# Delta-rule decays of the later units by a running product on VectorE, the copies of Y kept on VectorE

## The diff under test

For units 9 to 31 the decays no longer come from the wide product. In slot 5 three products (`decay_rows`; `ROWS` are the two ranges of rows, `pick` and `since_lhs` 0/1 patterns) lay out or sum the g of all these units, ScalarE takes the exponentials (`exp_rows`), and the rows are stored to memory. One slot ahead of use, three transfers per unit broadcast them to 64 partitions each. VectorE then forms the decays by one scan (multiply, then add the entries of `begin`) over 512 elements, and GpSimd multiplies the lower half of the token columns (`decay_low`). The scanned tile serves both as decays and as their causal form. On VectorE the scan stands behind the Q convolution; the output step now stands within the V0 convolution, the product with the Gram matrix within V1's and, in slots without the inversion's transposes, within K1's. `solve_load` fills the inversion's tile row by row instead of column by column. `Y_BY_ACT` is false: the copies of Y stay at the head of VectorE's slot.

```diff
+                def load_decay(u):
+                    if u == LAG:
+                        e.wait_ge(d_rows, 96)
+                        e.wait_ge(s_between, LAG)
+                    wait(e, s_scan, u - LAG)
+                    some = slice(u * GB, (u + 1) * GB)
+                    for n, p in (("decay_first", slice(0, 64)), ("decay_second", slice(64, 128))):
+                        e.dma_start(token_decay[p, :], scratch[n][some, :].rearrange("b l -> (b l)")[None, :]
+                                    .broadcast_to([64, GB * S])).then_inc(d_token, 16)
+                    if u == LAG:
+                        e.wait_ge(d_begin, 16)
+                    e.dma_start(by_seq(begin[64:128, :])[:, :, 0:S // 2],
+                                scratch["decay_low"][some, :][None, :, :].broadcast_to([64, GB, S // 2])).then_inc(d_token, 16)
...
+                def decay_rows():
+                    e.wait_ge(d_pick, 32)
+                    e.wait_ge(s_gpool, POOL_STEPS)
+                    e.wait_ge(s_ee, ROWS_SLOT)
+                    for lo, hi, at in ROWS:
+                        e.matmul(EB[0:hi - lo, at:at + ROW], decay[:, lo:hi], pick, start=True, stop=True)
+                    e.matmul(EB[:, 2 * ROW:], since_lhs, decay[:, GB * H:], start=True, stop=True).then_inc(s_rowmm, 1)
...
                     out = high_chain if joined(u) else chain
-                    if joined(u):
-                        e.wait_ge(s_ee, min(u + LAG, U))
+                    if u == 0:
+                        e.wait_ge(s_ee, LAG)
...
                     if live(uc) and not y_later:
                         chain_y(uc)
-                    if live(ub):
-                        decays(ub)
                     if live(uc):
...
+                def exp_rows():
+                    e.wait_ge(s_row0, 2)
+                    e.wait_ge(s_rowmm, 1)
+                    for i, (lo, hi, at) in enumerate(ROWS):
+                        for c in (slice(1, S), slice(S + S // 2 + 1, ROW)):
+                            e.activation(rows_of[i][0:hi - lo, c], EB[0:hi - lo, at + c.start:at + c.stop], ACT.Exp).then_inc(s_rows, 1)
+                    e.activation(since[:, GB * H:], EB[:, 2 * ROW:], ACT.Exp).then_inc(s_rows, 1)
...
                     if s in rope_slots:
                         ahead["rsqrt"](0, rope_slots[s])
-                    if live(ub):
-                        exp_between(ub)
+                    if Y_BY_ACT and live(uc) and s <= U:
+                        copy_y(uc)
...
+                def decay_gram(r, u):
                     gram = VC if r == 1 and u < LAG - 1 else GR
                     e.wait_ge(s_gram, 2 * u + r + 1)
                     if r == 0:
-                        e.wait_ge(s_ee, u + 1)
+                        if u < LAG:
+                            e.wait_ge(s_ee, u + 1)
+                        else:
+                            e.wait_ge(s_low, u - LAG + 1)
                         wait(e, s_slo, u - LAG + 1)
                     e.tensor_tensor(four(gE[u % LAG], r).rearrange("p b (l j) -> p b l j", j=NH),
                                     gram[:, :, S:S + T].rearrange("p b (l j) -> p b l j", j=NH),
                                     four(EE[u % 2], r)[:, :, :, None].broadcast_to([128, 4, S, NH]), ALU.mult).then_inc(s_gm, 1)
+
+                def decay_queries(r, u):
+                    gram = VC if r == 1 and u < LAG - 1 else GR
+                    e.wait_ge(s_gram, 2 * u + r + 1)
                     if r == 0:
-                        e.wait_ge(s_eem, u + 1)
+                        if u < LAG:
+                            e.wait_ge(s_eem, u + 1)
                         wait(e, s_wlo, u - LAG + 1)
-                    e.tensor_tensor(four(M[u % LAG], r), gram[:, :, 0:S], four(eem(u), r), ALU.mult).then_inc(s_gm, 1)
+                    e.tensor_tensor(four(M[u % LAG], r), gram[:, :, 0:S], eem(u)[:, 4 * r:4 * r + 4, :], ALU.mult).then_inc(s_gm, 1)
+
+                def scan_decay(u):
+                    e.wait_ge(d_token, 48 * (u - LAG + 1))
+                    wait(e, s_low, u - LAG)
+                    e.tensor_tensor_scan(flat(EE[u % 2]), token_decay[:], begin[:], 0.0, ALU.mult, ALU.add).then_inc(s_scan, 1)
...
-                    e.transpose(X[:, :, c].rearrange("p r c -> p c r"),
+                    e.transpose(X[:, c, :],
...
+                    woven = LAG < s <= U
+                    if live(uc) and s > LAG and not (Y_BY_ACT and woven):
                         copy_y(uc)
                     loading, turning = (solve_at(s, n) if s > LAG else None for n in (5, 8))
...
-                    if live(ub) and ub >= LAG:
+                    if woven:
                         convolve(Q, ub)
+                        scan_decay(ub)
...
-                    if live(uc):
+                    if woven:
+                        conv_step(V0, uc, 1)
+                        if live(uo):
+                            gate_output()
+                        conv_step(V0, uc, 2)
+                        conv_step(V0, uc, 3)
+                    elif live(uc):
                         convolve(V0, uc)
...
-                    if live(uc):
+                    if woven:
+                        conv_step(V1, uc, 1)
+                        conv_step(V1, uc, 2)
+                        decay_gram(0, ub)
+                        conv_step(V1, uc, 3)
+                        decay_queries(0, ub)
+                    elif live(uc):
                         convolve(V1, uc)
...
                         conv_step(K1, ua, 2)
+                        if woven and turning is None and live(ua):
+                            decay_gram(1, ub)
                         conv_step(K1, ua, 3)
+                        if woven and turning is None and live(ua):
+                            decay_queries(1, ub)
...
+                def decay_low(u):
+                    e.wait_ge(s_scan, u - LAG + 1)
+                    e.wait_ge(s_rows, 5)
+                    half = EE[u % 2][:, :, 0:S // 2]
+                    some = slice(u * GB, (u + 1) * GB)
+                    e.tensor_tensor(half, half, since[:, some, None].broadcast_to([128, GB, S // 2]), ALU.mult).then_inc(s_low, 1)
...
+                    if live(ub) and s > LAG:
+                        decay_low(ub)
+                    if live(ub) and s < LAG:
                         decayed_causal(ub)
-                    if live(ua) and s != LAG:
+                    if s < LAG:
...
+    first = key == 0
+    own = first[:, None] & (token[:, None] == u[None, :])
+    pick = np.concatenate([own, own,
+                           first[:, None] & (token[:, None] > u[None, :S // 2]) & (token[:, None] < S // 2)], axis=1).astype(f)
+    since_lhs = (first[:, None] & (token[:, None] >= S // 2) & (token[:, None] <= token[None, :])).astype(f)
+    begin = np.tile(u[None, :] == token[:, None], (1, GB)).astype(f)
```

More of the change, by code:

```diff
@@ L35, in build @@
         ("o", (128, NT, H, TILE)), ("kE", (128, TOK)), ("kO", (128, TOK)), ("kvtok", (128, NT, KVC)),
-        ("w_qn", (QC, XH, KVC)), ("w_uvo", (128, XH // 2, D)))}
+        ("w_qn", (QC, XH, KVC)), ("w_uvo", (128, XH // 2, D)),
+        ("decay_first", (U * GB, S)), ("decay_second", (U * GB, S)), ("decay_low", (U * GB, S // 2)))}
     with ExitStack() as st:
@@ L119 @@
 U = NG * H
+ROW = 2 * S + S // 2
 NS = 4
@@ L130 @@
 TINY = 1e-24
+SCANNED = U - LAG
+ROWS = ((GB * H, 3 * GB * H, 0), (3 * GB * H, U * GB, ROW))
+ROWS_SLOT = 5
+Y_BY_ACT = False
+POOL_STEPS = 3 + 14 + 4
 SOLVE = 13
@@ L148, in delta_phase @@
         EE = [t(f"decayed{i}", [128, GB, S]) for i in range(2)]
-        EEM = t("decayed_causal", [128, GB, S])
-        steps = t("steps", [128, GB, S])
+        begin = t("begin", [128, GB * S])
+        token_decay = t("token_decay", [128, GB * S])
         blob_a = [t(f"kq_weights{i}", [128, BLOB]) for i in range(2)]
@@ L189, in delta_phase @@
         q_sq.update({i: t(f"q_sq{i}", [128, GB, S]) for i in range(2, 7)})
-        between_l = t("between_lhs", [128, T])
-        between_r = t("between_rhs", [128, S])
-        causal = t("causal", [128, S])
+        since = t("since_half", [128, U * GB])
         w_ab = t("w_ab", [128, KD, 3 * H])
@@ L228, in delta_phase @@
         beta = flat(Y)
-        eem = lambda u: Wk if u == LAG - 1 else EEM
+        by_seq = lambda ap: ap.rearrange("p (b l) -> p b l", l=S)
+        EEM, steps = by_seq(begin[:]), by_seq(token_decay[:])
+        eem = lambda u: EE[u % 2][:] if u >= LAG else Wk[:] if u == LAG - 1 else EEM
+        constants = vT[1][:].rearrange("p b l j -> p (b l j)")
+        between_l, between_r, causal = constants[:, 0:T], constants[:, T:T + S], constants[:, T + S:T + 2 * S]
+        Vn4 = flat(Vn).rearrange("p (i c) -> p i c", i=4)
+        rows_of = [Vn4[:, i, 0:ROW] for i in range(2)]
+        pick, since_lhs = Vn4[:, 3, 0:ROW], gate[0][:, 0:2, :].rearrange("p b l -> p (b l)")
         VB, CH = flat(VC[:, 0:2, :]), flat(VC[:, 2:4, :])
@@ L255, in delta_phase @@
```

(88 more changed lines are left out.)

4 lines of the change are left out of this document (1 added, 3 removed).

## The computation

```python
q = _dwconv_silu(x @ Wq.T, conv_q).reshape(B, L, H, DH)
k = _dwconv_silu(x @ Wk.T, conv_k).reshape(B, T, H, DH)       # T = 2 L
v = _dwconv_silu(x @ Wv.T, conv_v).reshape(B, T, H, DH)
beta = jax.nn.sigmoid(x @ Wb.T).reshape(B, T, H) * 2.0
g = -jnp.exp(A_log) * jax.nn.softplus(x @ Wa.T + dt_bias)     # 0 at each token's second key
...
def step(state, inp):
    q_t, k_t, v_t, g_t, b_t = inp
    state = state * jnp.exp(g_t)[..., None, None]
    corr = jnp.einsum('bhk,bhkv->bhv', k_t, state)
    v_new = (v_t - corr) * b_t[..., None]
    state = state + jnp.einsum('bhk,bhv->bhkv', k_t, v_new)
    o_t = jnp.einsum('bhk,bhkv->bhv', q_t, state)
    return (state, o_t)
```

## Where the time went without the edit

| what | value |
| --- | --- |
| time, median of 3 runs | 1164.43 us (1164.43 to 1164.73) |
| span of the profiled execution | 1164.1 us, 28733 instructions |
| PE busy | 1114.7 us (96%) |
| DVE busy | 821.3 us (71%) |
| ACT busy | 703.5 us (60%) |
| POOL busy | 501.4 us (43%) |
| PE busy from 300 to 600 us | 99.63, 99.58 and 99.56 us of each 100 |
| DVE busy in the same stretches | 80.84, 77.55 and 76.91 us |
| PE share of the chain that ended last | 76% |

### Its profile

One profiled execution on the slowest core, in us unless ns is written; L12 is line 12 of the kernel. 1 busy time (PEld: TensorE's weight loads), 2 busy tenths in 40 slices (PEclk: granted clock), 3 DMA queues, 4 the chain that ended last, 5 costly groups with the idle time before them and its releaser, 6 DMA issues.

```text
span 1164.1 us, 28733 instructions
## 1 busy us (share of the span) xinstructions
PE 1114.7 (96%) x11460; PEld 768.8 (66%) x11460; DVE 821.3 (71%) x1452; ACT 703.5 (60%) x1215; POOL 501.4 (43%) x709
## 2 busy tenths in 40 slices
PE   8989799999999999999997899889999999999998
PEld 3444455555555555565554556679999899989987
DVE  5989668868868778778767665676566666565562
ACT  5767477667677676776775866645444444444443
POOL 1659475685684783883975812212000000011000
PEclk9999799999999999999999999999999999999999
DMA  4222234545545555565555642252222221111100
GB/s 124 61 54 69 69 55 78 98 98 73 117 80 75 109 82 94 103 121 123 120 84 145 190 133 75 44 175 49 52 51 52 69 52 47 47 46 48 30 20 10
DMA packets 147284, 93.74 MB, mean 81 GB/s; under 512 B 80688, under 2 KB 130736, under 8 KB 146256
## 3 DMA queue, kind: packets, MB, share of 16 engines
q1 hardware_dynamic: 146000, 91.71, 35.8%
q10 hardware_dynamic: 1152, 0.21, 0.1%
HBM read 54.77 MB, written 14.55 MB: 60 GB/s over the span
## 4 chain that ended last, share of the span: by engine, by line
PE 76%; DVE 10%; POOL 5%; ACT 4%; issue 3%; SPq 1%; DMA 1%; ACTq 0%; DVEq 0%; POOLq 0%
PE proj L535 21%; PE out L1673 5%; PE gram L550 5%; PE turned_v_chain L1673 5%; PE proj L1735 4%; PE turned_v_chain L1747 4%; DVE conv L1143 4%; PE proj L1612 4%; PE gram L1647 2%; PE turned_v_chain L541 2%; PE out L559 2%; POOL inverse L1378 2%; PE decays L566 2%; POOL rank_one L1375 2%; PE turned_v_chain L684 2%
## 5 line engine op out<-in xcount | busy, mean ns | idle before, releaser
L1143 DVE SCALAR_TENSOR_TENSOR conv<-proj,kq_weights,conv 128x504 f32<-128x504 f32 (+2 forms) x261 | 189.8, 732 | 25.8 <-ACT conv L865 19.3
L535 PE MATMUL proj<-xT,vg_weights 128*128 128x512 f32 x384 | 189.8, 618 | 4.8 <-DVE conv L1143 2.0
L1990 POOL TENSOR_TENSOR rope<-rope_part,rope_part 128x512 f32<-128x512 f32 x32 | 42.1, 1336 | 321.5 <-DVE rope_part L1921 321.5
L535 PE MATMUL proj<-xT,kq_weights 128*128 128x512 f32 x348 | 168.7, 610 | 5.4 <-DVE conv L1143 5.1
L1143 DVE SCALAR_TENSOR_TENSOR conv<-proj,vg_weights,conv 128x504 f32<-128x504 f32 (+2 forms) x192 | 140.6, 733 | 39.3 <-ACT conv L865 34.3
L1378 POOL TENSOR_TENSOR inverse<-inverse,rank_one 128x30 f32<-128x30 f32 (+14 forms) x240 | 125.5, 523 | 18.8
L1375 POOL TENSOR_TENSOR rank_one<-inverse 128x30 f32<-128x30 f32 (+14 forms) x240 | 117.2, 488 | 22.2 <-DVE inverse L1187 7.3
L535 PEld LDWEIGHTS proj<-xT,kq_weights 128*128 128x128 f32 x348 | 62.4, 190 | 80.8 <-issue 69.4
L535 PEld LDWEIGHTS proj<-xT,vg_weights 128*128 128x128 f32 x384 | 68.4, 192 | 69.2 <-issue 61.3
L550 PEld LDWEIGHTS gram<-keys_q 128*64 128x64 f32 x896 | 56.8, 136 | 42.5 <-issue 24.9
L865 ACT ACTIVATE conv<-proj,kq_weights 128x512 f32<-128x512 f32 x87 | 59.6, 685 | 41.3 <-PE proj L535 40.9
(11 more groups left out here) (263 smaller groups left out, 2471.8 us busy)
## 6 DMA issues: line engine op xcount, KB each, us to landing
kq_weights<-in_kq_w SPq DMA_DIRECT2D x32, 390.0 KB, 6.9
vg_weights<-in_vg_w SPq DMA_DIRECT2D x32, 390.0 KB, 6.2
o_scratch<-oT SPq DMA_DIRECT2D x32, 256.0 KB, 2.2
o_in<-o_scratch SPq DMA_DIRECT2D x16, 512.0 KB, 4.0
o_rs<-o_rs_quarters SPq DMA_DIRECT2D x88, 64.0 KB, 5.9
diagonal<-gram_decayed SPq DMA_DIRECT2D x128, 32.0 KB, 1.9
inverse<-inverse SPq DMA_DIRECT2D x32, 128.0 KB, 2.8
q_first<-rope SPq DMA_DIRECT2D x128, 32.0 KB, 1.9
```

The source lines that it names most:

```text
L535: mm = e.matmul(bank(c, u)[:], w[:, (k * 3 + c % 3) * 128:(k * 3 + c % 3 + 1) * 128], xT[g][:, k, :], start=(k == 0), stop=(k == KD - 1))
L1143: e.scalar_tensor_tensor(acc(c, u)[:, :, back:], src[:, :, 0:S - back], weights(c, u)[:, j:j + 1], acc(c, u)[:, :, back:], ALU.mult, ALU.a ...
L1990: e.tensor_tensor(turned[half][:].rearrange("p b r q -> p r b q"), parts[2 * half][:], parts[2 * half + 1][:], op).then_inc(s_turned, 1)
```

## Expected

TensorE was taken to bound the kernel where the change acts. Slot savings of 8.6 us, less about 1 us in slot 5, gave 1164.4 - 8 = 1156.5 us, with a range of 1147 to 1164 us.

## Measured

New time over old: 0.9954, so close to no change.

The changed kernel takes 1159.32 us, median of 5 runs (1157.08 to 1161.85), against 1164.43 us (1164.18 to 1164.77) for the kernel before. The ratio is 0.9954, 95% interval 0.9937 to 0.9972: 5.1 us or 0.5% faster. The profiled execution has a span of 1157.2 us, 6.9 us less than the profiled one before. So the 5.1 us of the medians is the figure to go by. The changed kernel spreads over 4.8 us in its five runs here and the old one over 0.6 us (beside the experiments, in 19 runs, over 6.8 us), so single microseconds are read slot by slot from the trace and not from the times.

What follows compares the result with a forecast made beforehand.

Steps and rivals of the forecast that it cites:

- The kernel is faster, by less than the product is worth: Whole kernel: 1164.4 us falls to 1156.5 us, most of the product's gain lost to a wait; faster by over 0.2%: 0.8.
- The product was priced at 1.06 us: TensorE, between the products that start Y and the V0 projection: up to 23 x 1.06 = 24 us leave the engine.
- V1 waits for the Q convolution behind the copies of Y: V1 projection, wanted at 495.2 without the product, begins at about 495.9 us, since the convolution can't come earlier.
- nearly nothing is won: Slots after two wide transposes (2.16 and 2.01 us): VectorE is late already, so nearly nothing is saved.
- 0.36 us won in slots with the small transpose, 0.6 us in the others: V1's start on TensorE: 0.36 us saved per slot, 0.6 us in slots without the small transpose.
- 16 slots win 0.5 us, 6 win 0.1 us, 8.6 us in all: Sum over slots: 16 x 0.5 us and 6 x 0.1 us give 8.6 us saved.
- About 1 us lost in slot 5 to the row products and exponentials: Slot 5: the added row products and exponentials cost about 1 us, taken off the 8.6 us.
- The scan is cheap for TensorE: VectorE's 23 scans, 0.7 to 1.5 us each, lie in idle time behind the Q convolution and cost TensorE little.
- The rival, a VectorE bound kernel at 1171 us: 1.5 us scans and transposes make VectorE bound half the slots, each 0.7 us longer; slower by over 0.2%: 0.1.

## Looking back

### Why the prediction was right, and where it was off

The main cause of the outcome: taking the wide decay product out frees 0.96 us of TensorE in each of 22 slots, 21 us, but the V1 projection two steps further on writes the PSUM bank that the Q convolution still reads, and that convolution on VectorE starts only after the copies of Y, which wait for TensorE's products of this slot. TensorE's waits for a convolution rose from 2.0 to 12.8 us, and its idle time from 135 to 620 us from 4.2 to 17.3 us. With the copies of Y moved to ScalarE and nothing else changed, these waits vanished and the kernel took 1146.2 us, 0.983 of the kernel before's time in the same series of runs (1165.4 us); the changed kernel took 1159.3 us, 0.995 of the kernel before's time in its own series (1164.4 us). With the product put back alone the kernel took 1165.9 us, the time of the kernel before.

- **The kernel is faster, by less than the product is worth.** Forecast 1156.5 us, range 1147 to 1164; measured 1159.3, a gain of 5.1 us instead of 8. Direction and mechanism held. The product was priced at 1.06 us from the chain of waits; V0's start moved by 0.96 us. That price was only an upper bound and did not enter the sum.
- **V1 waits for the Q convolution behind the copies of Y.** Held: it waited 0.31 us in an ordinary slot, 0.56 us where the small transpose of `k_norm` (0.21 us) also stands ahead, 1.22 to 1.28 us after the two wide transposes of the inversion (2.1 and 1.9 us), where the forecast that nearly nothing is won came out at 0.0 us.
- **0.36 us won in slots with the small transpose, 0.6 us in the others.** This term was too large: 0.23 to 0.24 and mostly 0.48 us. I took V1's old start from the chain of waits (496.30 us), where it stands 0.07 us later than on TensorE's timeline (496.23), and let it start the moment the convolution ended, while it starts 0.06 us later. Both together add 0.13 us to a difference of a quarter to half a microsecond.
- **16 slots win 0.5 us, 6 win 0.1 us, 8.6 us in all.** The count was right but for one slot, the sizes were not: 17 slots won 6.6 us, 0.39 us each (six 0.23 to 0.24, nine 0.43 to 0.48, one 0.27, and slot 10, part of which ran at the lower clock, 0.69), and the five after the wide transposes won nothing. Slot 32 began 6.6 us sooner net of what slot 9 had.
- **About 1 us lost in slot 5 to the row products and exponentials.** Not found: slot 9 began at 121.06 to 122.09 us in the five kernels that have them and at 122.10 us in the kernel before. With the product back and all the rest of the change in place the ratio to the kernel before was 0.9999 (0.9982 to 1.0015). So the sum had 2 us too much won and 1 us too much lost, and that these errors partly cancel is luck.
- **The scan is cheap for TensorE.** Held. I bounded it by 0.7 to 1.5 us; it took 1.22 us, and cut to 64 elements (0.28 us) it left the kernel at 1158.2 us with the same 13 us of waits, and slots 11 to 31 at 438.0 us against 438.1. The idle time that takes it in is the one ahead of V1's convolution (1.01 us in the kernel before, 499.95 us, and none in the changed one); ahead of V0's there was none.
- **The rival, a VectorE bound kernel at 1171 us,** did not come. VectorE's busy time from 135 to 620 us rose from 380.6 to 402.4 of 485 us, 83%.

The spread from run to run, 1157.1 to 1161.9 us, need not come from the change. It did not shrink without the transfers (1156.6 to 1162.5 us), and in the same series the kernel before spread as widely: the 14 runs with a mean granted TensorE clock of 0.989 or more took 1164.3 to 1166.7 us, the 5 with 0.984 to 0.987 took 1168.1 to 1171.1 us. In the one long execution with a trace (without the transfers, 1162.0 us) the slots with the scan took as long as ever, and the granted clock from 600 to 700 us was 0.91 instead of 0.98. The clock fell to its lower level of 1.2 GHz three times there, each time during or just behind an idle spell of TensorE of 1.6 to 1.9 us. In the changed kernel's trace an idle time of 2.8 us at 604.5 us was followed by no fall, so what decides it stays open.

### What to carry to other kernels

When work is removed from an engine that is 99% busy, look for the next wait on that engine that was just barely met: here V1 could have begun 0.23 or 0.48 us sooner than it did, by the kind of slot, and not at all after the wide transposes, and that slack, not the 0.96 us removed, was the gain. The remedy is to shorten what stands ahead of the releasing step (the copies of Y), and relief behind it is worth nothing: taking 0.88 us a slot from VectorE ahead of the Q convolution made slots 11 to 31 shorter by 438.1 - 426.4 = 11.7 us, taking 0.93 us a slot behind it made them shorter by 0.1 us. Read such slacks from one view only, since two views can place the same start 0.07 us apart.

### What the runs showed of the hardware

A scan costs about 2.1 ns per element: (1215 - 281) / (512 - 64) ns. A product of two tiles, one in PSUM and one in SBUF, costs about half of that: (680 - 412) / (512 - 256) = 1.05 ns. Lines of the changed kernel, ns min/median/max:

```profile
L1249 DVE TENSOR_TENSOR_SCAN decayed<-token_decay,begin x23: 1211/1215/1698, 133.9 to 594.2; 128x512 f32<-128x512 f32 x23
L1233 DVE TENSOR_TENSOR gram_decayed<-gram,decayed x56: 627/680/682, 34.3 to 606.8; 128x512 f32<-128x512 f32 x56
L1244 DVE TENSOR_TENSOR kq_decayed<-gram,decayed x46: 402/412/418, 140.7 to 607.4; 128x256 f32<-128x256 f32 x46
```

The Trainium skill, page "DVE: opcode table, instruction layouts, handler registers and perf-mode slots", section "Datapath and trigger behaviour", says that the built-in scan runs at half throughput. The traces agree, with 2.1 against 1.05 ns per element.

The two longest scans, 1.70 us at 239.76 us and 1.68 us at 323.20 us, are ones that began while GpSimd was in an elimination step. Both engines of the changed kernel, at 323 and at 469 us:

```profile
323.20 1.68 DVE L1249 TENSOR_TENSOR_SCAN decayed<-token_decay,begin 128x512 f32<-128x512 f32 x1
...
468.77 1.21 DVE L1249 TENSOR_TENSOR_SCAN decayed<-token_decay,begin 128x512 f32<-128x512 f32 x1
```

```profile
323.16 0.64 POOL L1490 TENSOR_TENSOR inverse<-inverse,rank_one 128x240 f32<-128x240 f32 x1
...
468.97 1.14 POOL L1487 TENSOR_TENSOR rank_one<-inverse 128x84 f32<-128x84 f32 x1
470.18 0.35 POOL L1490 TENSOR_TENSOR inverse<-inverse,rank_one 128x84 f32<-128x84 f32 x1
```

The first scan is 0.46 us longer than the median, and GpSimd's step ran 0.60 us into it. In the second case GpSimd began 0.20 us into the scan, and its step over 84 elements took 1.14 us where the next one of that size took 0.35; it ended 0.13 us after the scan. So the two engines held each other up, and in these two rows the later one waited. At 406.6 us it was the other way: GpSimd's step is shown 0.03 us ahead of the scan, and it was the step that took 1.68 us while the scan took its 1.22; starts this close do not tell which engine came first. The Trainium skill, page "SBUF — State Buffer", section "SBUF: two separate sides", calls the port pair that VectorE and GpSimd share an exclusive lock, held for a whole instruction, and counts among what takes it a VectorE operation with two SBUF inputs against a GpSimd operation that reads SBUF. The rows at 323 and 469 us agree with it; the scan has two SBUF inputs, and both GpSimd steps read the tile `inverse`. It cost TensorE nothing here: slots 15 and 19, with the two long scans, took 20.19 us like slots 11 and 23.
